# Accumulating scatters into x rows in place of stored and gathered expert results

## What was changed

Each token's two shares are placed by slot (three bf16 parts times the slot masks, summed by 16 small matmuls, reduced by VectorE). ScalarE scales each tile of results by its slots' shares as it copies it, and GpSimd adds it to the rows of `x_sum`, a copy of x in DRAM, by an indirect DMA with an add. Slots without a token add into spare rows. At the end of the stage the SP queue loads `x_tok` anew. The 16 gathers and the adds of VectorE go. The weights of layer 1 start to load without waiting for gathers. Of the second-layer units, turned and kept before the sigmoids until now, only the first stays there; the others lie among the scores and after them. The first shared product comes before the ranking of layer 1, the first unit of layer 3 is quantised after the routing, and each step of layer 1 turns the unit before the one it turned until now, until one step turns two.

```diff
-        ys0 = nc.dram_tensor("ys0", [T0 * P, CH], FP32, kind="Internal").ap()
+        x_sum = nc.dram_tensor("x_sum", [1 + TOK + P, CH], FP32, kind="Internal").ap()
...
+            sp.dma_start(x_sum[1:1 + TOK, :], x_in).then_inc(x_sum_set, 16)
+            sp.dma_start(x_sum[1 + TOK:, :], zeros[:, 0:CH]).then_inc(x_sum_set, 16)
...
-            with sp.Fori(0, T0 - 2) as t:
-                store_results(S0, ys0, t, t + 1)
-            for t in (T0 - 2, T0 - 1):
-                store_results(S0, ys0, t, t + 1)
+            sp.wait_ge(S0.up_ps, T0)
             for src, dst in ((w1_1_in, w1_1), (w3_1_in, w3_1), (w2_1_in, w2_1)):
+                if dst is w2_1:
+                    sp.wait_ge(S0.y_ps, T0)
                 sp.dma_start(dst[:, :, 0:1, :], src[:, :, 0:1, :]).then_inc(ld_shared1, 16)
-            for t, e0, e1 in ((0, 1, 2), (2, 2, 3), (TILES - 1, 3, 5), (TILES - 1, 5, 7), (TILES - 1, 7, 9)):
-                sp.wait_ge(gathered[t], 32)
-                if e0 >= 3:
-                    sp.wait_ge(gather_used, TILES)
+            sp.wait_ge(S0.y_out, 16 * T0)
+            for t in range(TILES):
+                sp.dma_start(x_tok[:, t, :], x_sum[1 + t * P:1 + (t + 1) * P, :]).then_inc(x_summed[t], 16)
+            for e0, e1 in ((1, 2), (2, 3), (3, 5), (5, 7), (7, 9)):
...
+            def add_to_x(t):
+                pool.wait_ge(S0.y_sb, t + 1)
+                pool.indirect_dma_start(
+                    out=x_sum, out_offset=bass.IndirectOffsetOnAxis(ap=sum_row[:, t:t + 1].bitcast(U32), axis=0),
+                    in_=y_b[:, :], in_offset=None, compute_op=ALU.add).then_inc(S0.y_out, 16)
+            pool.wait_ge(x_sum_set, 32)
+            pool.wait_ge(sum_rows_known, 1)
+            pool.wait_ge(shares_turned, 1)
             for g in range(GROUPS):
                 pool.wait_ge(S0.xT_ps, g + 2)
                 gather_x0(g + 2)
+                if g > 0:
+                    add_to_x(g - 1)
                 add_own_terms(GROUPS + g, g, meanwhile=(2 * g, 2 * g + 1) if g < U2 else ())
...
-                if j == LAYERS * GROUPS - 1:
-                    pool.wait_ge(S0.y_out, 16 * T0)
-                    gather_back(0)
+                add_to_x(t - 3)
                 add_own_terms(j, j % GROUPS)
-            for t in range(1, TILES):
-                gather_back(t)
...
-            pool.wait_ge(wq_made, U2)
             for i in range(2):
+                pool.wait_ge(w2_rounded, i + 2)
                 load_unit3(i, i)
...
-            unit3_result(0, 0)
-            load_unit3(2, 0)
             pool.wait_ge(routed, 2)
             for t in range(TILES // 2):
                 scatter1(t)
+            unit3_result(0, 0)
+            load_unit3(2, 0)
+            for t in range(TILES // 2, TILES - 1):
+                scatter1(t)
             unit3_result(1, 1)
             load_unit3(3, 1)
-            for t in range(TILES // 2, TILES - 1):
-                scatter1(t)
+            scatter1(TILES - 1)
             unit3_result(2, 0)
             load_unit3(4, 0)
-            scatter1(TILES - 1)
...
             x_turn(S0, 1, slots_in(S0))
+            pe.wait_ge(shares_placed, 1)
+            for i in range(2 * TILES):
+                mm = pe.matmul(psF[:, :, :], at_offset[:, i, :], share_in_tile[:, i, :, :],
+                               start=(i == 0), stop=(i == 2 * TILES - 1))
+            mm.then_inc(shares_turned, 1)
...
-            for j in range(T0 + GROUPS - 2, LAYERS * GROUPS):
+            for j in range(T0 + GROUPS - 2, LAYERS * GROUPS - 1):
                 turn_group(j)
-            for u in range(U2):
-                turn_unit2(u, first=(u == 0))
+            turn_unit2(0, first=True)
+            turn_group(LAYERS * GROUPS - 1)
...
-                if t == TILES // 2 - 1:
+                if t == 4:
+                    turn_unit2(1)
+                elif t == 5:
                     x_turn(S1, 0, shared, first=True)
+                elif t == 6:
+                    turn_unit2(2)
             score(1, TILES - 1)
-            rank(1)
             pe.wait_ge(ld_shared1, 16 * 3)
             gate_up(S1, 0, F1, *w1e(0), first=True)
+            rank(1)
+            turn_unit2(3)
             x_turn(S1, 1, shared)
+            turn_unit2(4)
...
-            turn_unit3(0)
-            step1(1, 0, 0, shared, 1, first=True)
-            with pe.Fori(2, AHEAD - 1) as t:
-                step1(t, 0, 0, shared, t)
-            step1(AHEAD - 1, 0, 0, expert, AHEAD - 1)
+            step1(1, 0, 0, shared, 0, first=True)
+            for t in range(2, AHEAD - 1):
+                step1(t, 0, 0, shared, t - 1)
+            step1(AHEAD - 1, 0, 0, expert, AHEAD - 2)
+            pe.wait_ge(ld_w1, 16 * 3)
+            step1(AHEAD, 1, 0, expert, AHEAD - 1)
+            turn_unit3(AHEAD)
+            pe.wait_ge(ld_w1, 16 * 3 * 2)
+            step1(AHEAD + 1, 2, 1, expert, AHEAD + 1)
             pe.wait_ge(ld_w1, 16 * 3 * 5)
-            with pe.Fori(AHEAD, AHEAD + E - 1) as t:
+            with pe.Fori(AHEAD + 2, AHEAD + E - 1) as t:
...
-            def keep_y(S, t, stored):
+            def keep_y(S, t, stored, scale=1.0):
...
-                act.activation(y_b[:, :], psY[:, :], ACT.Copy).then_inc(S.y_sb, 1)
+                act.activation(y_b[:, :], psY[:, :], ACT.Copy, scale=scale).then_inc(S.y_sb, 1)
...
+            def sigmoid_x1(t):
+                sigmoid_x(t, x_summed[t], 16)
...
+                thirds = [rs[:, i:i + 2, :] for i in (2, 6, 8)]
+                for x, rest_of_x in zip(thirds, thirds[1:]):
+                    link(tt(rest_of_x, x, half(x, 1), ALU.subtract))
+                for i, x in enumerate(thirds):
+                    third = x.rearrange("p i t -> p (i t)").bitcast(BF16).rearrange("p (s two) -> p s two", two=2)
+                    done = tt(share_in_tile[:, :, i, :], in_tile[:, :, :],
+                              third[:, :, 1:2].to_broadcast([P, 2 * TILES, T0]), ALU.mult)
+                done.then_inc(shares_placed, 1)
...
+            dve.wait_ge(shares_turned, 1)
+            dve.tensor_reduce(out=share_of, in_=psF.rearrange("p i t -> p t i"), axis=AX.X, op=ALU.add)\
+               .then_inc(shares_known, 1)
...
-            def combine0(t):
-                dve.wait_ge(gathered[t], 32)
-                link(stt(x_tok[:, t, :], back_a[:, t, :], V[2][:, t:t + 1], x_tok[:, t, :], ALU.mult, ALU.add))
-                stt(x_tok[:, t, :], back_b[:, t, :], V[3][:, t:t + 1], x_tok[:, t, :], ALU.mult, ALU.add)\
-                    .then_inc(gather_used, 1)
...
-            quant3(0, 0, 0, U2, lambda: None)
             route1()
...
-            for t in range(AHEAD + 2):
+            for t in range(AHEAD):
+                quant3(t, t % 2, t // 2, U2 + t - 1 if t > 1 else None, lambda: h1_and_y(t))
+                if t == 0:
+                    shares1()
+            quant3(AHEAD, AHEAD % 2, AHEAD // 2, U2 + AHEAD - 1, lambda: None)
+            for t in range(AHEAD, AHEAD + 2):
                 quant3(t + 1, (t + 1) % 2, (t + 1) // 2, U2 + t, lambda: h1_and_y(t))
```

More of the change, by code:

```diff
@@ L120, in program @@
         y_b = sb("y_b", [P, CH])
-        back_a, back_b = (w1_1[:, k, 3:E + 1, :].rearrange("p e f -> p (e f)")[:, 0:TILES * CH]
-                          .rearrange("p (t c) -> p t c", t=TILES) for k in range(KT))
         back1 = w1_1[:, 0, 1:E + 1, :].rearrange("p e f -> p (e f)")[:, 0:TILES * CH]\
@@ L189, in program @@
         row_of = sb("row_of", [P, 1])
+        no_row = sb("no_row", [P, 1])
+        sum_f, share_of = (spare[:, 2304 + i * 32:2304 + i * 32 + T0] for i in range(2))
+        sum_row = spare[:, 2304 + 64:2304 + 64 + T0].bitcast(I32)
         at_offset = spare[:, 1028:1028 + TILES * P].bitcast(BF16).rearrange("p (s o) -> p s o", s=2 * TILES)
@@ L192, in program @@
         row_in_tile = spare[:, 368:368 + 2 * TILES * T0].bitcast(BF16).rearrange("p (s i t) -> p s i t", s=2 * TILES, i=2)
+        share_in_tile = spare[:, 368:368 + 3 * TILES * T0].bitcast(BF16).rearrange("p (s i t) -> p s i t", s=2 * TILES, i=3)
         slot_w1 = sb("slot_w1", [P, TILES], I32)
@@ L210, in program @@
         psI = psB[:, 896:896 + 2 * T0].rearrange("p (i t) -> p i t", i=2)
+        psF = psB[:, 896:896 + 3 * T0].rearrange("p (i t) -> p i t", i=3)
         ld_x, ld_small, ld_gate, ld_w0, ld_shared1, ld_w1, ld_idx2 = (sem(n) for n in (
@@ L235, in program @@
         scattered1, shares_made = sem("scattered1"), sem("expert_shares_made")
+        shares_placed, shares_turned, shares_known = (sem(n) for n in (
+            "shares_of_slots_placed", "shares_of_slots_turned", "shares_of_slots_known"))
+        x_sum_set, sum_rows_known = sem("x_sum_set"), sem("x_sum_rows_of_slots_known")
+        x_summed = [sem(f"x_with_layer0_loaded_{t}") for t in range(TILES)]
         gathered, gather_used = [sem(f"gathered_{t}") for t in range(TILES)], sem("gathered_rows_used")
@@ L352, in load_slots @@
```

(140 more changed lines are left out.)

## What the kernel has to compute

```
layer 0: 8 experts of width 512, the two best per token, each result weighted by its share
layer 1: 8 experts of width 352, the best per token, 128 slots each; plus a shared expert on all tokens
layer 2: x and weights rounded to fp8 per row (gate and up 704 wide, columns reordered by an index)
layer 3: x and weights rounded to fp8 per block of 32 (gate and up 1024 wide)

x = x + L0_ffn(L0_cond(x)); x = x + L1_ffn(L1_cond(x))
x = x + L2_ffn(L2_cond(x)); x = x + L3_ffn(L3_cond(x))
```

## Where the time went without the edit

| | before |
|---|---|
| median of 3 runs | 532.67 us (531.74 to 533.72) |
| profiled execution, its time | 531.91 us |
| profiled execution, span | 530.3 us |
| PE (TensorE matmul) busy | 440.9 us, 83% |
| DVE (VectorE) busy | 451.8 us, 85% |
| ACT (ScalarE) busy | 242.4 us, 46% |
| POOL (GpSimd) busy | 211.4 us, 40% |
| mean granted TensorE clock | 0.913 of full speed |

### One profiled run, no edit

One profiled execution on the slowest core, in us unless ns is written; L12 is line 12 of the kernel. 1 busy time (PEld: TensorE's weight loads), 2 busy tenths in 40 slices (PEclk: granted clock), 3 DMA queues, 4 the chain that ended last, 5 costly groups with the idle time before them and its releaser, 6 DMA issues.

```text
span 530.3 us, 7615 instructions
## 1 busy us (share of the span) xinstructions
PE 440.9 (83%) x1918; PEld 286.3 (54%) x1919; DVE 451.8 (85%) x768; ACT 242.4 (46%) x470; POOL 211.4 (40%) x245
## 2 busy tenths in 40 slices
PE   0777616999999999963578999997799999999987
PEld 0655403566656556531565667664465655665655
DVE  3999886889999999997678999676998979998974
ACT  4211333444444466533644445554357856632321
POOL 4434003887666666558518556178001100000000
PEclk9989756999999999995559999996999999999998
DMA  8993100231111111126587232230000000000000
GB/s 258 434 431 117 40 0 20 76 95 59 40 40 40 40 40 40 40 80 216 186 323 303 88 109 89 85 89 0 2 0 0 0 1 0 11 10 20 10 12 20
DMA packets 20759, 45.89 MB, mean 87 GB/s; under 512 B 3137, under 2 KB 14274, under 8 KB 20226
## 3 DMA queue, kind: packets, MB, share of 16 engines
q1 hardware_dynamic: 15458, 32.80, 16.7%
q0 software_dynamic: 4128, 11.80, 7.6%
q10 hardware_dynamic: 1152, 1.05, 0.6%
HBM read 37.39 MB, written 8.26 MB: 86 GB/s over the span
## 4 chain that ended last, share of the span: by engine, by line
PE 49%; DVE 32%; issue 7%; DMA 5%; ACT 3%; POOL 3%; DVEq 1%; SPq 0%; ACTq 0%; POOLq 0%
PE psA L655 14%; PE psB L655 13%; PE psY L655 12%; PE psH L603 5%; DVE spare L1330 3%; DVE later L1290 3%; DVE big L1496 2%; PE psX L603 2%; DVE qs L1477 2%; DVE acc L1304 2%; DMA xg<-c_rows,token_of 1%; DVE later L1321 1%; DMA v_cb<-side_in 1%; DVE both_b L1523 1%; DVE spare L1321 1%
## 5 line engine op out<-in xcount | busy, mean ns | idle before, releaser
L655 PE MATMUL psA<-big,xgT 128*128 (+3 forms) x220 | 85.5, 500 | 1.7 <-ACT xgT L977 1.6
L655 PE MATMUL psB<-big,xgT 128*128 (+3 forms) x220 | 81.9, 483 | 0.0
L655 PE MATMUL psY<-big,hT_b 128*128 (+3 forms) x280 | 68.5, 386 | 1.5 <-ACT hT_b L990 0.8
L655 PEld LDWEIGHTS psB<-big,xgT 128*128 128x128 f32 (+1 forms) x220 | 36.9, 168 | 36.1 <-issue 25.9
L655 PEld LDWEIGHTS psY<-big,hT_b 128*128 128x128 f32 (+1 forms) x280 | 51.2, 194 | 8.0 <-issue 1.5
L977 ACT ACTIVATE xgT<-psX 128x256 f32<-128x256 f32 (+1 forms) x55 | 20.8, 378 | 72.5 <-PE psX L603 72.5
L655 PEld LDWEIGHTS psA<-big,xgT 128*128 128x128 f32 (+1 forms) x220 | 34.0, 169 | 25.4 <-issue 15.7
L1304 DVE RECIPROCAL acc<-acc 128x256 f32<-128x256 f32 x24 | 41.8, 1742 | 1.2 <-POOL acc L439 1.0
L586 POOL TENSOR_TENSOR v_cb<-ek,ratio (+1 forms) x16 | 10.9, 700 | 79.1 <-ACT ek L1244 77.6
L459 POOL DMA_INDIRECT xg<-c_rows,token_of x23 | 25.0, 1087 | 38.9 <-DVE token_of L1412 27.6
L439 POOL TENSOR_TENSOR acc<-acc,ratio 128x256 f32<-128x256 f32 x24 | 24.2, 1009 | 39.5 <-DVE acc L1298 39.3
(11 more groups left out here) (272 smaller groups left out, 1025.3 us busy)
## 6 DMA issues: line engine op xcount, KB each, us to landing
big<-w_in SPq DMA_DIRECT2D x3, 4096.0 KB, 27.3
big<-w_in SPq DMA_DIRECT2D x6, 704.0 KB, 9.4
spare<-w3q_in POOLq DMA_DIRECT2D x12, 256.0 KB, 3.0
ys<-y_b SPq DMA_DIRECT2D x23, 128.0 KB, 1.8
big<-w_in SPq DMA_DIRECT2D x3, 768.0 KB, 11.6
big<-w_in SPq DMA_DIRECT2D x6, 352.0 KB, 3.8
big<-w_in SPq DMA_DIRECT2D x3, 384.0 KB, 5.1
x_tok<-x_in SPq DMA_DIRECT2D x1, 1024.0 KB, 9.5
```

The lines of the kernel that those rows point to most:

```text
L655: mm = pe.matmul(ps, a, b, start=(i == 0), stop=(i == len(terms) - 1))
```

## Timing with the edit

The kernel now needs 1.3% more time.

The changed kernel takes 539.4 us (median of 4 runs, 537.96 to 541.19) against 532.75 us before (4 runs): ratio 1.0133, 95% interval 1.0111 to 1.0155. It is slower. Its profiled execution has a span of 539.4 us and is the slowest of its four, so differences of spans are somewhat larger than those of medians.

A forecast was written before the change was run, and what follows sets the result against it. TensorE was taken to set the pace in the first expert layer, about 6.2 us a tile. The terms -11.5 + 5 - 3 + 4.5 + 1 summed to -4, about 528.5 us, range 519 to 542.

The forecast's parts named there:

- the way there that the forecast named: First expert layer: accumulating scatters landing in 6 us, not 4.5, overrun the result buffer, about 550 us; slower had chance 0.28.
- A scatter more in four early tiles: First expert layer, tiles where GpSimd also issues weight gathers: an extra issue of about 1.3 us each adds 4 to 5 us.
- A scatter in the later tiles: First expert layer, later tiles: the issue fits in the 2.00 us GpSimd idles before the denominator's add.
- The one result buffer: First expert layer: if an accumulating scatter lands within 4.5 us, the single buffer is free just before the next tile.
- Shares placed ahead of the loop: Before the first expert layer's tile loop: placing the shares adds 1 us.
- The rival of the forecast: First expert layer: landings of 6 us overrun the result buffer by about 1 us in 22 tiles; slower had chance 0.28.
- The passage to layer 1: Between expert layers: gathers go, sigmoids begin ten microseconds earlier, first slot scatter moves from 279.08 to about 267.5, gaining 11.5 us.
- The landing near 240.5: End of the first expert layer: last scatter, issued where the first gather was at 236.94, lands near 240.5.
- The unit behind the routing: Last layer's weight unit quantised after routing returns nearly 5 us; say 3 come back as early units stop waiting behind scatters.

## Afterwards

### Why the prediction was wrong

The prediction was 528.5 us, faster by 4 us; the kernel takes 539.4 us, slower by 1.33%.

The main cause is two losses that outweigh the gain. First, in five early tiles of the first expert layer GpSimd already issued two weight gathers per tile and was busy for the whole period. In four of them the accumulating scatter came on top, and these tiles went from about 6.1 to 8.1 us: 8.5 us lost between the fourth and the eighth tile. Second, one unit of the last layer's weights was quantised after the routing instead of before it and caught up in one step of layer 1. In that step TensorE stood for 6.12 us and then ran at the lower clock: it took 12.13 us instead of 4.67. With one gather per tile taken out of the early tiles the kernel took 534.02 us, with the unit put back alone 534.53 us, and with both 529.1 us, against a kernel before of 531.84 us on that chip. Each undoing gains 4 to 5 us, neither alone makes the kernel faster than it was, and both do (ratio 0.9935, 0.9911 to 0.996).

The measured time lies inside the stated range of 519 to 542 us, but on the slower side, which had a chance of 0.28; the way there that the forecast named, scatters that land late, is not the one that was taken.

Point by point:

- *A scatter more in four early tiles, 4 to 5 us.* The mechanism was right, the size was not. The prediction took 1.3 us per scatter, the price of a gather with its gap (four of them are 5.2 us, a little over the 4.5 in its sum). An accumulating scatter holds GpSimd 1.74 us plus 0.30 us of gap, 2.05 us to the next start, 8.2 us in four tiles; with a plain scatter in its place it was 1.40 us. The tiles lost 8.5 us.
- *A scatter in the later tiles, nothing.* Right: it fills the 2.00 us in which GpSimd idled, and the tile stays at 6.38 us.
- *The one result buffer, no wait if the scatter lands within 4.5 us.* Right that it does not set the pace: the scatter lands in a median of 3.8 us, and taking a gather away shortened the tile by 1.28 us, about that gather and its gap. The rival of the forecast, 550 us through landings of 6 us, did not come about.
- *Shares placed ahead of the loop, 1 us.* The kernel was 1.9 us late by the fourth tile; two executions with the same program up to there differ by 0.7 us.
- *The passage to layer 1, 11.5 us gained.* Right in kind: 9.0 us (the first slot scatter 1.3 us late after a stage that ended 10.3 us late). Of the missing 2.5 us, 1.3 are a misreading: the scatter at 279.08 that was taken for the first was the second; the first was at 277.75. For the other 1.2 us the trace has a candidate that no run tests: the first shared product now stands ahead of the ranking on TensorE, at the lower clock (granted 0.50 from 264 to 276 us), and VectorE idles 3.34 us for the ranking. The landing near 240.5 does not follow from its rows either: 236.94 and 4.5 make 241.4.
- *The unit behind the routing, 5 us lost less 3 that come back.* This step failed most. It was priced at VectorE's time for a unit, 4.95 us, as if no more could be lost by it. But in layer 1 VectorE works in a fixed order: a unit's first half, then h (gate result times up result), then the unit's second half. The caught-up unit had no h in between, so the next h came only at 308.98, and ScalarE's copy of the unit turned before, which stands in its order behind VectorE's next unit, only at 309.89; this copy ended TensorE's wait of 6.12 us. The clock fell as well. The step lost 7.5 us, and none of it came back: another 1.2 us were lost between the first slot scatter and that step, where TensorE waits for its slot rows. With the unit put back before the routing the step took 4.65 us, and the step before it, which needs the slot rows, came only 0.5 us later: VectorE loses nothing by the unit there, since it waits for the ranking anyhow, still 2.07 us. That run puts back the order of four engines at once; how much is VectorE's and how much ScalarE's stays open.

Worked out again from what was measured: 1.9 and 8.5 ahead of the eighth tile, -9.0 in the passage, 1.2 from the first slot scatter to the first tile of layer 1 that holds an expert's slots, and 7.5 from there to the next tile make +10.1, close to the traced +9.7 us at VectorE's adds of layer 1's gathered rows and +9.1 us of the spans. The medians differ by 6.7 us; the execution traced after the change was its slowest, 1.8 us above its median, and the one before lay 0.8 us below its own.

The load moved with the operation: the stores before went through the SP queue and cost GpSimd nothing. That an accumulating DMA has to be issued by GpSimd is stated in the Trainium skill, DMA: Bandwidth & Descriptors, section SWDGE vs HWDGE vs iDMA; no run here tries another engine. The Trainium skill, DMA: Bandwidth & Descriptors, section Anatomy of one DMA, gives a DMA of GpSimd 2.0 us and its bytes at 436 GB/s, by which 128 KB would land in 2.3 us, an estimate. The plain scatter landed in 2.5 us, the adding one in 3.8, and there the measurement decides.

### What to carry to other kernels

When work moves to an engine with a low average load, look for the few tiles in which it has no idle time at all: 40% busy before did not say that five tiles were full. Price the operation in the form in which it is issued (with the add, with its gap), not by its nearest relative. And where two engines pass work in a fixed order inside each step, an extra piece of work can cost the other engine more than the piece itself (here 7.5 us for a unit of 4.95 us); put it where its engine waits anyhow.

### What was not expected of the hardware

An indirect DMA of 128 rows of 1 KB with an add held GpSimd for 1.6 to 1.8 us, without the add for 1.0 to 1.2 us; it landed in a median of 3.8 instead of 2.5 us. After 6.12 us without work TensorE's granted clock was 0.53 in the next 3.5 us, and four matmuls that take 1.35 us at full clock took 2.16.
